# Layer 0's edge products of four tiles in float32r, from high and low parts

## What was changed

Only layer 0's edge product changes, and what feeds it.

- The product of tiles 0 to 3 becomes two float32r products of 384 columns each. The stationary side has 128 rows: the 64 rows of edge values twice, cut by VectorE into high parts in one half and low parts in the other. It is multiplied once with the high and once with the low parts of the weights; signs are folded into both sides.
- The fifth tile keeps a float32 product, of 96 columns.
- The bias of tiles 0 to 3 is added to the projected rows while these are made, by one more float32r product in each of their 25 groups.
- VectorE makes the parts in two steps each round, slots 0 to 2 and slots 3 and 4, by a mask and a multiply-subtract each (`split_parts`). The raw rows come twice from DRAM on SyncE's queue, one buffer for both steps, so a load waits for the split before it. The load on ScalarE's queue keeps only the fifth tile's 16 rows.
- The table of far windows, which is needed only if some window does not fit, is loaded where it is used; its maximum is found from a column that TensorE turns.

```diff
@@ def edge_products(k, turn):
             if k == 0:
                 pe.wait_ge(edge_in, 16 * number(turn) + 16)
+            for g, slots in enumerate(PART_GROUPS):
+                if k == slots.start:
+                    pe.wait_ge(parts_split, 2 * number(turn) + (g + 1))
             pe.wait_ge(picks_copied, picks_before(turn) + (picks_of(k, turn)[0] + ROUND + 1))
-            nc.tensor.matmul(bank[edge_home[k]][:, 0:TILES * H1], edge_t(k, odd(turn)),
-                             w_edge[:, :, :].rearrange("p t n -> p (t n)"),
-                             start=True, stop=True).then_inc(multiplied, 1)
+            for part in range(2):
+                nc.tensor.matmul(bank[edge_home[k]][:, 0:NEAR_TILES * H1], edge_parts[:, k, :],
+                                 w_parts[:, part, :, :].rearrange("p t n -> p (t n)"),
+                                 start=(part == 0), stop=(part == 1))
+            nc.tensor.matmul(bank[edge_home[k]][:, (TILES - 1) * H1:TILES * H1], edge_t(k, odd(turn)),
+                             w_last[:, :], start=True, stop=True).then_inc(multiplied, 1)
@@ VectorE
+        def split_parts(g, turn, picks_done):
+            slots, done = PART_GROUPS[g], before(turn, 2, 2) + (g + 1)
+            count = slots.stop - slots.start
+            raw = edges_raw[:, 0:count, :]
+            high = placed_flat[:, 0:count * P].rearrange("p (k e) -> p k e", e=P)
+            dve.wait_ge(parts_in, 16 * COPIES * done)
+            dve.wait_ge(picked, picks_done)
+            nc.vector.tensor_scalar(high.bitcast(I32), raw.bitcast(I32), HIGH_BITS, HIGH_BITS,
+                                    ALU.arith_shift_right, ALU.logical_shift_left).then_inc(parts_masked, 1)
+            dve.wait_ge(parts_masked, done)
+            nc.vector.scalar_tensor_tensor(out=edge_parts[:, slots, :], in0=raw, scalar=low_side[:, 0:1],
+                                           in1=high, op0=ALU.mult, op1=ALU.subtract
+                                           ).then_inc(parts_split, 1)
+            dve.wait_ge(parts_split, done)
@@ VectorE's chunks, after the selection
+                if layer == 0 and k == 0:
+                    split_parts(1, turn, picks_before(turn) + (ROUND + picks_of(SELECT, turn)[-1] + 1))
+                if layer == 0 and k == 2 and not last:
+                    split_parts(0, step_on(turn, 1), picks_before(step_on(turn, 1)) + (ROUND + 1))
@@ SyncE
+        def load_parts(g, i):
+            slots = PART_GROUPS[g]
+            for copy in range(COPIES):
+                sp.dma_start(
+                    edges_raw[copy * COPY_ROWS:(copy + 1) * COPY_ROWS, 0:slots.stop - slots.start, :],
+                    edge16[bass.ds(SLOTS * i + slots.start, slots.stop - slots.start), 0:COPY_ROWS, :
+                           ].rearrange("k r e -> r k e")
+                ).then_inc(parts_in, 16)
...
             with sp.Fori(0, ITERS - 1) as i:
                 sp.wait_ge(squares_up, NBATCHES * i + NBATCHES)
                 load_owners(i + 1, owner_in, owners_in[0][0])
+                sp.wait_ge(parts_split, 2 * i + 1)
+                load_parts(1, i)
+                sp.wait_ge(parts_split, 2 * i + 2)
+                load_parts(0, i + 1)
@@ ScalarE, load_edges
-                act.dma_start(edges[0:EDGE_ROWS, slots, 0:P],
-                              edge16[bass.ds(SLOTS * i, SLOTS), :, :].rearrange("k d e -> d k e")
-                              ).then_inc(edge_in, 16)
+                act.dma_start(edges[0:D_EDGE, slots, 0:P],
+                              edge16[bass.ds(SLOTS * i, SLOTS), COPY_ROWS:EDGE_ROWS, :
+                                     ].rearrange("k d e -> d k e")).then_inc(edge_in, 16)
@@ preparation, once for each of 25 groups
+            nc.tensor.matmul(bank[2 + g % 2][:, 0:GROUP * H1], bias_signs[:, :],
+                             bias_parts[:, :, :].rearrange("p j n -> p (j n)"), start=True, stop=False)
```

More of the change, by code:

```diff
@@ L115, in gnn_kernel @@
     PLACES = ITERS * PICK_ROWS
-    SUM_COLS = max(N + 2 * WINDOW, P * BLOCKS)
+    SUM_COLS = N + 2 * WINDOW
+    NEAR_TILES = TILES - 1
+    COPY_ROWS = NEAR_TILES * D_EDGE
+    COPIES = 2
+    PART_GROUPS = (slice(0, 3), slice(3, SLOTS))
+    PART_SLOTS = 3
     WIDES = 3
@@ L150, in gnn_kernel @@
         sums = sb("sums", [P, SUM_COLS])
-        w_edge = sb("w_edge", [P, TILES, H1])
+        w_last = sb("w_last", [P, H1])
+        w_parts = sb("w_parts", [P, 2, NEAR_TILES, H1], F32R)
+        low_side = sb("low_side", [P, 1])
         w1b_ext_t = sb("w1b_ext_t", [P, SUMS])
@@ L411, in prepare @@
             hidden_t = sb("hidden_t", [P, 2, P], scope=scope)
+            w_raw = sb("w_raw", [P, NEAR_TILES, H1], scope=scope)
+            w_high = sb("w_high", [P, NEAR_TILES, H1], scope=scope)
+            signs = sb("signs", [P, 1], scope=scope)
+            bias_raw = sb("bias_raw", [2, GROUP, H1], scope=scope)
+            bias_high = sb("bias_high", [2, GROUP, H1], scope=scope)
+            bias_parts = sb("bias_parts", [2, GROUP, H1], F32R, scope=scope)
+            bias_signs = sb("bias_signs", [2, P], F32R, scope=scope)
             x_in = [sem(f"x_in{step}") for step in range(LN_STEPS)]
             edge_weights_in = sem("edge_weights_in")
+            part_weights_in = sem("part_weights_in")
+            weights_split = sem("weights_split")
+            bias_in = sem("bias_in")
+            bias_split = sem("bias_split")
+            bias_ready = sem("bias_ready")
             sources_in = sem("sources_in")
@@ L440, in prepare @@
             N_DIAGONALS = 2 * GROUP
-            N_EDGE_WEIGHTS = TILES + 2
+            N_EDGE_WEIGHTS = 3
+            N_PART_WEIGHTS = NEAR_TILES * COPIES
+            N_CLEAR = 5
             LEAD = 2
@@ L478, in _ @@
                         load_nodes(step)
+                    for copy in range(COPIES):
+                        for t in range(NEAR_TILES):
+                            first = copy * COPY_ROWS + t * D_EDGE
+                            sp.dma_start(w_raw[first:first + D_EDGE, t, :], w1a[D:D + D_EDGE, :]
+                                         ).then_inc(part_weights_in, 16)
                     sp.dma_start(w1b_ext_t[0:H1, 0:H1], w1b_t).then_inc(mean_weights_in, 16)
@@ L513, in copy_self @@
                                        ).then_inc(self_copied, 1)
[L515 to L522, removed]
+                    act.dma_start(bias_raw[:, :, :], spread(b1a.partition_broadcast(2), GROUP, 1)).then_inc(bias_in, 16)
+                    act.wait_ge(diagonals_clear, N_CLEAR)
+                    act.dma_start(w_last[0:D_EDGE, :], w1a[D:D + D_EDGE, :]).then_inc(edge_weights_in, 16)
+                    act.dma_start(w_last[D_EDGE:D_EDGE + 1, :], b1a.unsqueeze(0)).then_inc(edge_weights_in, 16)
+                    act.dma_start(w_last[PICK_ROW:P, :], w1a[0:D, :]).then_inc(edge_weights_in, 16)
                     act.wait_ge(ln_eps_ready, 1)
@@ L609, in _ @@
                             pe.wait_ge(done, count)
+                        if g == 0:
+                            pe.wait_ge(bias_ready, 2)
+                        nc.tensor.matmul(bank[2 + g % 2][:, 0:GROUP * H1], bias_signs[:, :],
+                                         bias_parts[:, :, :].rearrange("p j n -> p (j n)"), start=True, stop=False)
                         nc.tensor.matmul(bank[2 + g % 2][0:NP, 0:GROUP * H1], hidden_t[:, g % 2, 0:NP],
-                                         w_msg[:, :, :].rearrange("p j n -> p (j n)"), start=True,
+                                         w_msg[:, :, :].rearrange("p j n -> p (j n)"), start=False,
                                          stop=True).then_inc(products, 1)
@@ L677, in place, with split_bias @@
                                                        op0=ALU.mult, op1=ALU.add).then_inc(places_ready, 1)
+                    def split_bias():
+                        low_row = ident[0:2, 1:2]
+                        dve.wait_ge(ident_ready, 1)
+                        nc.vector.tensor_scalar(bias_signs[:, :], low_row.broadcast_to([2, P]), 2.0, -1.0, ALU.mult,
+                                                ALU.add).then_inc(bias_ready, 1)
+                        dve.wait_ge(bias_in, 16)
+                        nc.vector.tensor_scalar(bias_high[:, :, :].bitcast(I32), bias_raw[:, :, :].bitcast(I32),
+                                                HIGH_BITS, HIGH_BITS, ALU.arith_shift_right,
+                                                ALU.logical_shift_left).then_inc(bias_split, 1)
+                        dve.wait_ge(bias_split, 1)
+                        nc.vector.scalar_tensor_tensor(out=bias_parts[:, :, :], in0=bias_raw[:, :, :], scalar=low_row,
+                                                       in1=bias_high[:, :, :], op0=ALU.mult, op1=ALU.subtract
+                                                       ).then_inc(bias_ready, 1)
@@ new lines, in split_weights @@
+                    def split_weights():
```

(68 more changed lines are left out.)

26 lines of the change are left out of this document (18 added, 8 removed).

## What the kernel has to compute

```python
h = relu(layernorm(x))
# layer 0 (edge_attr has 16 columns)
m = concatenate([h[src], edge_attr_16], axis=1)
m = maximum(m @ w1a + b1a, 0.0)          # 48 -> 96
m = m @ w1b + b1b
s = segment_sum(m, dst); cnt = segment_sum(1, dst)
agg = s / maximum(cnt, 1.0)
x = x + maximum(concatenate([h, agg]) @ w2a + b2a, 0.0) @ w2b + b2b
# layer 1
h = relu(layernorm(x))
x = x + (1.0 + eps) * h + segment_sum(relu(h[src] + edge_attr_32), dst)
```

## The kernel as it stood

| what | value |
|---|---|
| time, median of 3 runs | 7364.19 us (7357.53 to 7372.87) |
| time of the profiled execution | 7360.31 us |
| its span in the trace | 7358.2 us |
| granted TensorE clock, mean | 0.919 of full |
| TensorE products, busy | 6443.1 us (88%) |
| TensorE weight loads, busy | 5450.2 us (74%) |
| VectorE, busy | 3782.7 us (51%) |
| ScalarE, busy | 4356.3 us (59%) |
| GpSimd, busy | 4528.7 us (62%) |
| edge products L998, 1250 records | 624.7 us busy, 581 ns mean |
| picks L977, per part (high, low) | 4242.4 and 4118.4 us busy |

### Its profile

The page is one execution under the profiler, slowest core; times in us unless marked ns, Lnnn a source line. Parts: engine busy times, 40 slices in busy tenths (PEclk is TensorE's granted clock), DMA queues, the critical chain, the costliest instruction groups (busy, mean ns, idle before and its releaser), DMA issues. The chain is left out here.

```text
span 7358.2 us, 106642 instructions
## 1 busy us (share of the span) xinstructions
PE 6443.1 (88%) x32834; PEld 5450.2 (74%) x32835; DVE 3782.7 (51%) x9052; ACT 4356.3 (59%) x8692; POOL 4528.7 (62%) x4799
## 2 busy tenths in 40 slices
PE   7888888888888888888888888888888888888888
PEld 5777777677777777777777777777777777777777
DVE  5444443444434434444446666666666666666665
ACT  5555555555555555555556666666666666666664
POOL 5666666666666666666654666666666666666665
PEclk8888999988999988899988999999999999999999
DMA  3222222222221222222211111111111111111111
GB/s 104 55 55 54 54 55 55 56 55 54 56 55 54 54 55 55 54 57 56 54 44 42 43 44 44 42 41 44 44 44 39 44 44 44 42 41 44 44 42 36
DMA packets 331462, 367.43 MB, mean 50 GB/s; under 512 B 87161, under 2 KB 256536, under 8 KB 331166
## 3 DMA queue, kind: packets, MB, share of 16 engines
q0 software_dynamic: 152000, 160.05, 10.0%
q1 hardware_dynamic: 46276, 130.67, 5.3%
q10 hardware_dynamic: 133146, 76.25, 3.7%
HBM read 358.17 MB, written 8.46 MB: 50 GB/s over the span
## 5 line engine op out<-in xcount | busy, mean ns | idle before, releaser
L977 PE MATMUL bank<-part_high,owner_hot 125*128 125x448 f32 (+1 forms) x10500 | 4242.4, 404 | 211.3 <-issue 156.3
L977 PE MATMUL bank<-part_low,owner_hot 125*128 125x448 f32 (+1 forms) x10500 | 4118.4, 392 | 167.8 <-issue 166.3
L953 POOL DMA_INDIRECT gathered<-projected_rows,indices x2500 | 2366.4, 947 | 1410.1 <-issue 715.2
L953 POOL DMA_INDIRECT gathered<-hidden_rows,indices x2250 | 2137.5, 950 | 1266.4 <-issue 848.3
L977 PEld LDWEIGHTS bank<-part_high,owner_hot 125*128 125x128 f32 x10500 | 2137.6, 204 | 513.5 <-issue 238.5
L977 PEld LDWEIGHTS bank<-part_low,owner_hot 125*128 125x128 f32 x10500 | 2133.0, 203 | 420.1 <-issue 198.6
L1218 DVE SCALAR_TENSOR_TENSOR hidden<-window_f,places_now,bank 128x512 f32<-128x512 f32 x1500 | 1105.7, 737 | 1146.0 <-remote 596.8
L1080 ACT ACTIVATE owner_hot<-owner_in,minus_piece 125x256 fp32r<-125x256 f32 (+2 forms) x3948 | 1591.4, 484 | 138.7 <-remote 88.5
L1085 ACT ACTIVATE owner_hot<-owner_hot 125x1792 fp32r<-125x1792 f32 (+1 forms) x750 | 1275.5, 1701 | 23.8
L1273 DVE TENSOR_TENSOR sums<-sums,bank 97x48 f32 (+1 forms) x1250 | 246.2, 197 | 1612.0 <-remote 1312.0
L1007 PEld LDWEIGHTS bank<-hidden,messages 128*97 128x97 f32 x6250 | 647.1, 171 | 397.0 <-issue 390.3
(11 more groups left out here) (125 smaller groups left out, 2709.3 us busy)
## 6 DMA issues: line engine op xcount, KB each, us to landing
owner_in<-owner_rows SPq DMA_DIRECT2D x188, 448.0 KB
edges<-in_edge ACTq DMA_DIRECT2D x124, 400.0 KB
gathered<-projected_rows,indices POOLq DMA_INDIRECT x2500
gathered<-hidden_rows,indices POOLq DMA_INDIRECT x2250
hidden<-owner_rows SPq DMA_DIRECT2D x62, 448.0 KB
edges<-in_edge ACTq DMA_DIRECT2D x124, 200.0 KB
projected_rows<-projected SPq DMA_DIRECT2D x25, 168.0 KB
sources<-in_src_cols SPq DMA_DIRECT2D x1, 1562.5 KB, 7.3
```

What stands on the lines that cost most here:

```text
L953: pool.indirect_dma_start(gathered_rows(k, row)[:, t, :], None, table, bass.IndirectOffsetOnAxis(ap=index(k, odd(turn))[:, t:t + 1], axis= ...
L977: last = nc.tensor.matmul(bank[pick_home[home]][:, 0:PITCH * D].rearrange("p (f b) -> p f b", b=PITCH)[:, :, 0:rows.shape[2]], pick_hot(pi ...
```

## On the chip

The edit cost 1.3% of the run time.

| | before | changed |
|---|---|---|
| time, median of 6 runs | 7363.78 us (7357.53 to 7372.87) | 7458.84 us (7451.33 to 7464.85) |
| ratio | | 1.0127 (95% interval 1.0114 to 1.0140) |
| span of the profiled execution | 7358.2 us | 7453.6 us |
| first gather of layer 0's loop | 62.16 us | 94.44 us |
| first gather of layer 1's loop | 3922.50 us | 4012.08 us |

A forecast was written before the change was run, and what follows sets the result against it. The prediction took TensorE to set the pace in the undisturbed part of layer 0's rounds. It summed 7364 - 185 (saving) + 50 (VectorE and queue costs) = 7230 us, range 7110 to 7370 us.

The forecast's parts named there:

- in the undisturbed part TensorE sets the pace, so what is taken from it there should be taken from the end.: Layer 0's loop, some 20 us of each 30 us round: TensorE's saved work should shorten the kernel, 155 us in 625 chunks.
- the saving at the product: Layer 0's edge product, start to transpose: 0.55 us left of 0.81 us, 0.25 us saved in a chunk.
- the 185 us that it counted: Total saving forecast in layer 0's loop: 155 us in 625 chunks plus 30 us for chunks at a reduced clock.
- one chunk in five as running at a reduced clock: Layer 0's loop: in these chunks the edge product's saving is up to twice as large, 30 us more.
- changes by a few microseconds.: Preparation, before layer 0's loop: its time was said to change by only a few microseconds.
- 1.5 us a round: VectorE in layer 0's loop: two masks and two multiply-subtracts a round take about 1.5 us together.
- 50 us were put against them: Layer 0's loop: 0.4 us a round taken off for VectorE's added work and SyncE's added loads, 50 us.
- The rival named for a slower kernel: Layer 0's loop: late load delays VectorE and TensorE, clock falls longer; 2 us more a round, about 7430 us; slower: 21%.

## Looking back

### Why the prediction was wrong

**The outcome.** 7230 us was forecast, 134 us less than before; measured were 7458.84 beside 7363.78 us, 95 us more. The main cause of the miss: TensorE's work doesn't set the pace of layer 0's loop. With 0.6 us of TensorE's work taken out of each chunk of the kernel before, 375 us in all, and nothing else changed, the time went from 7431.0 to 7424.7 us (ratio 0.9992, 0.9983 to 1.0002). So the change had next to nothing to win there, and what was left of it were its costs: 29 to 35 us in preparation and 50 to 60 us in the loop, most of them from the new loads.

**What the 95 us are**, in the runs. On the chip where the changed kernel was timed again it took 1.0116 of the kernel before (88 us); the parts below come from ratios on another chip, so each can be off by 15 to 20 us:

- The bias product in preparation: 29 to 35 us. Without it the kernel took 1.0069 of before, with its 2 rows filled up to 128 by zeros 1.0077, and the loop's first gather started at 65 instead of 94 to 98 us.
- The products in the loop, with neither splits nor loads: about 8 us more than before (43 us in all, 35 of them in preparation; -5 to 20 us by the interval). One further product a chunk in the kernel before cost 17 us (1.0023, 1.0013 to 1.0032), so the larger number of products may be why this isn't zero; that is argued, not shown.
- VectorE's splits: 10 us or nothing (1.0072 with them, 1.0058 without, overlapping intervals).
- The loads on SyncE's queue: 33 us (1.0116 with them, 1.0072 without). On one chip, from the first gather of layer 0 to the first of layer 1, it was 3914.9 us without them and 3956.8 to 3960.8 us with them, 42 to 46 us. How they cost it isn't shown: VectorE waits for them only 0.2 us a round.

**The step that failed: "in the undisturbed part TensorE sets the pace, so what is taken from it there should be taken from the end."** TensorE was without a gap for 20 us of each round of 30, and then had gaps for 10. A round is one cycle through all engines, and the stretch with gaps is in the same cycle: work removed from the dense stretch became idle time. With the edge product of the kernel before cut from 480 to 96 columns its idle time rose from 430 to 672 us of 3500, 417 us of it right before the edge product (155 before), and the granted clock fell from 0.91 to 0.86. In the changed kernel idle time rose from 430 to 534 us and the clock fell from 0.91 to 0.89. The prediction had the right size of the saving at the product, 0.55 us forecast and 0.54 us measured for what was 0.81 us, and the wrong idea that it reaches the end: of the 185 us that it counted, none arrived.

**The clock.** The forecast counted one chunk in five as running at a reduced clock, where up to twice as much is saved, 30 us in all. It was the reverse: after a longer gap more of the work runs at the lower level. From the first to the last gather of layer 0 the records of the granted clock stand at 1.2 instead of 2.4 GHz for 706 us before and for 859 us after. The Trainium skill (TensorE: Matmul & The Clock Gate, Part 1: The HAM clock gate) says that the slow rate is the default, and that sustained activity lifts it and an idle spell brings it back; in the loop the trace agrees, the mean clock of 10 us is 0.71 in the stretch with the gap (before) and right behind it (changed).

**Preparation: "changes by a few microseconds."** It grew by 32 us, and this is a third of the outcome. That was given without a working; 25 new products at the 0.17 us that the forecast put on 384 columns would be 4 us. But the new product's stationary side has 2 rows, and with it in every group TensorE ran through preparation at half its rate: a float32 product of 384 columns took 1.64 instead of 0.81 us. With the 2 rows filled up to 128 by zeros the same product took 0.81 us again, and the kernel 29 us less.

**VectorE and the queue.** The splits were put at 1.5 us a round and take 1.82 us. Together with the loads 50 us were put against them; the runs give 33 to 46 us for the loads and 10 us or nothing for the splits. That term was about right. The rival named for a slower kernel, a load that comes too late behind the owners so that VectorE waits, didn't happen: VectorE waits 0.2 us a round there. The time came out slower for the reasons above.

**What stays open** is what does set the loop's pace. Less work on TensorE (0.9992), on ScalarE (0.9989, 0.9979 to 0.9998) or on VectorE (1.0002, 0.9992 to 1.0012) moved the kernel before by at most 10 us. The traces point at GpSimd and at what it waits for. It issues a gather every 1.25 us, 20 in a round, which is 25 of the 30 us, and the rest are stops like this one of the kernel before:

```profile
2010.82 0.94 POOL L953 DMA_INDIRECT gathered<-projected_rows,indices  x1 [0.30 <-issue]
2012.07 0.94 POOL L953 DMA_INDIRECT gathered<-projected_rows,indices  x1 [0.30 <-issue]
2016.28 0.94 POOL L953 DMA_INDIRECT gathered<-projected_rows,indices  x1 [3.26 <-remote]
```

From 200 to 3700 us these stops add 5.1 us to the 25 us of a round in the kernel before, 5.5 us in the changed one, 5.3 us with the edge product cut to 96 columns, and 5.4 us with less work on ScalarE or on VectorE. The program has GpSimd wait for TensorE's picks before every second gather, and of the 304 stops before, 255 end 0.5 to 0.9 us after the trace records the signal of a pick. So a round of GpSimd is its gathers at a fixed spacing and these stops, and how long the stops are hardly depends on how much work TensorE has. That is a reading of the traces and not shown by a run: neither a loop with fewer gathers nor one in which GpSimd doesn't wait for the picks was tried, nor one with fewer instructions. It isn't a plain wait for rows either: VectorE adds to the gathered rows only 14 to 19 us after the last gather of their chunk was issued (medians by slot).

### What to carry to other kernels

Before a cheaper product is built, take the product's work out of the kernel that stands, with the data left stale, and time it: here that one edit would have shown 6 of 375 us. An engine that is busy without a gap for two thirds of a cycle need not be the bound of the cycle, if in the last third it waits; look at the wait that ends last in the whole round, not at the dense part, and add up each engine's issues over the round: 20 gathers at 1.25 us filled 25 of 30 us here, on an engine that the profile shows as 62% busy. And a small product with few rows on its stationary side, put among large ones, can slow them all (1.64 instead of 0.81 us here); filling its rows with zeros cured it.

### What the runs showed of the hardware

**A 2-row product among full ones.** In preparation the change adds a product with 2 rows on its stationary side to each of 25 groups. With it TensorE was busy for 10.00 of every 10 us from 20 to 80 us and ran at half its rate. Without it, or with its rows filled up to 128 by zeros, it was busy for 5 to 9 of 10 us from 20 to 60 us, and the same passes ran twice as fast. The busy time from 20 to 30 us (PE, PEld, DVE, ACT, POOL, granted clock, DMA share, GB/s) of the kernel before, of the changed one and of the one with zeros:

```profile
20.00:30.00 10.00, 7.94 (x34) 5.36 (x35) 7.03 (x13) 6.78 (x24) 1.70 (x2) 1.00 0.63 188
```

```profile
20.00:30.00 10.00, 10.00 (x21) 5.55 (x21) 3.88 (x7) 3.30 (x11) 0.00 (x0) 1.00 0.38 112
```

```profile
20.00:30.00 10.00, 8.48 (x39) 5.93 (x38) 7.09 (x13) 7.07 (x23) 1.70 (x2) 1.00 0.58 174
```

From 20 to 40 us the granted clock reads 1.00 in the kernel before and in the changed one alike, so the length of a known pass (1.64 or 0.81 us for the two passes of 384 columns) told the rate, and the column didn't. The Trainium skill (TensorE: Matmul & The Clock Gate, Part 1: The HAM clock gate) has the clock follow how busy the engine is; here the busier engine was the slower, and the measurement decides.

**Signals that come late, and gaps with no wait in them.** In the kernel before, the gap of a round looks like this (timeline; the last column is idle time and what ended it):

```profile
2009.71 0.75 DVE L1218 SCALAR_TENSOR_TENSOR hidden<-window_f,places_now,bank 128x512 f32<-128x512 f32 x1 [6.44 <-remote]
...
2012.53 0.26 ACT L1091 COPY edges<-bank 32x128 f32<-32x128 f32 x1 [8.15 <-remote]
...
2012.93 1.04 PE L998 MATMUL bank<-w_edge,edges 128*128 128x480 f32 x2 [2.80 <-ACT edges L1091]
...
2013.92 0.93 PE L1007 MATMUL bank<-hidden,messages 128*97 128x48 f32 x6
...
2015.34 0.87 PE L1007 MATMUL bank<-hidden,messages 128*97 128x48 f32 x4 [0.48 <-issue]
```

The copy at 2012.53 waits only for a transpose whose record starts at 2006.04 us, and the selection at 2009.71 for a pick whose last product ends in the trace at 2005.39 us. Both start 4 to 6 us after the record of what they wait for. They are not late themselves: the trace also records semaphore updates (the signals by which engines wait for one another), though not all, and those of this transpose and this pick stand at 2012.51 and 2009.68 us, 0.02 and 0.03 us before the copy and the selection. It is TensorE's signals that come long after the records of its products, whose ends are modelled. Elsewhere in the round a signal is recorded 0.01 us after that end (2001.58 and 2001.57 us for the transpose one chunk earlier).

The late ones also come in bunches: five different signals of TensorE stand between 2015.41 and 2015.66 us. From 200 to 3700 us the kernel before has 229 moments with at least four of its signals within 0.3 us, two in a round; at none of them was a gather running on GpSimd, the last had ended 1.7 us earlier (median), and the next started 0.9 us later. The changed kernel has 231, and again none during a gather. GpSimd waits for these signals, so this doesn't say which holds up the other.

And the ten passes of the window sum (L1007), between which no semaphore is waited for, come apart into six and four with 0.48 us between them, in the next round with gaps of 0.85 and 1.89 us. Such gaps inside groups sum to about 2 us of TensorE's time a round, in the kernel before and in the changed one. No run here shows what they are, or what delays the signals.
